# Four dense PSUM banks and another order of work in a conditioned transformer block

**Profile.** One profiled execution on the slowest core, in us unless ns is written; L12 is line 12 of the kernel. 1 busy time (PEld: TensorE's weight loads), 2 busy tenths in 40 slices (PEclk: granted clock), 3 DMA queues, 4 the chain that ended last, 5 costly groups with the idle time before them and its releaser, 6 DMA issues.

```text
span 755.3 us, 20582 instructions
## 1 busy us (share of the span) xinstructions
PE 684.5 (91%) x8518; PEld 626.7 (83%) x8518; DVE 525.7 (70%) x1127; ACT 349.5 (46%) x601; POOL 299.7 (40%) x381
## 2 busy tenths in 40 slices
PE   6879898998989899898998989899898998989897
PEld 5769796988979798797978979798797988979787
DVE  5554967768587776957767587776958767696643
ACT  3554724536263362725436263362625436263443
POOL 1022524345342534524354352534524354352422
PEclk9989999999999999999999999999999999999999
DMA  8521001020100202001020100202001020100101
GB/s 276 160 71 48 11 16 56 0 69 0 42 28 0 69 0 69 0 18 51 0 69 0 42 28 0 69 0 69 0 26 43 0 69 0 50 19 0 57 2 43
DMA packets 30145, 29.69 MB, mean 39 GB/s; under 512 B 4784, under 2 KB 28272, under 8 KB 30128
## 3 DMA queue, kind: packets, MB, share of 16 engines
q1 hardware_dynamic: 30128, 29.44, 12.7%
HBM read 25.11 MB, written 4.33 MB: 39 GB/s over the span
## 4 chain that ended last, share of the span: by engine, by line
DVE 33%; PE 25%; POOL 14%; ACT 11%; issue 8%; DMA 6%; SPq 4%; DVEq 0%; POOLq 0%; ACTq 0%
PE dense L310 20%; DVE probs_t L863 9%; DMA x_ln<-in_x_dram 5%; POOL g_lo L1122 5%; DVE probs L781 5%; DVE row_max L776 4%; ACT gelu L621 3%; PE att L310 3%; DVE h_lo L835 3%; DVE h L818 3%; POOL y_buf L1114 3%; ACT L621 3%; POOL y_buf L1112 2%; DVE row_sum L787 2%; SPq L230 2%
## 5 line engine op out<-in xcount | busy, mean ns | idle before, releaser
L863 DVE STREAM_TRANSPOSE probs_t<-probs 32x256 f32<-32x256 f32 x448 | 195.4, 436 | 7.3
L310 PE MATMUL dense<-h_hi,wqkv_hi 128*128 128x256 f32 x512 | 149.7, 292 | 13.0 <-ACT gelu L621 7.9
L310 PE MATMUL dense<-h_lo,wqkv_hi 128*128 128x256 f32 x512 | 145.8, 285 | 0.0
L310 PE MATMUL dense<-h_hi,wqkv_lo 128*128 128x256 f32 x512 | 145.6, 284 | 0.0
L589 ACT ACTIVATE qk<-dense 128x512 f32<-128x512 f32 x128 | 74.6, 595 | 133.8 <-PE dense L310 133.8
L310 PEld LDWEIGHTS dense<-h_hi,wqkv_hi 128*128 128x128 f32 x512 | 99.0, 193 | 18.0 <-ACT gelu L621 10.7
L1098 POOL TENSOR_TENSOR probs<-probs,row_inv 128x512 f32<-128x512 f32 x64 | 66.5, 1051 | 90.8 <-DVE row_inv L789 90.8
L1112 POOL TENSOR_TENSOR y_buf<-y_buf,gate 128x256 f32<-128x256 f32 x31 | 22.7, 733 | 193.8 <-DVE y_buf L876 193.8
L310 PEld LDWEIGHTS dense<-h_lo,wqkv_hi 128*128 128x128 f32 x512 | 99.2, 194 | 0.0
L310 PEld LDWEIGHTS dense<-h_hi,wqkv_lo 128*128 128x128 f32 x512 | 99.1, 194 | 0.0
L871 DVE TENSOR_TENSOR att_lo<-att,att_hi 128x512 fp32r<-128x512 f32 x64 | 41.4, 686 | 75.4 <-ACT att_hi L589 75.4
(11 more groups left out here) (99 smaller groups left out, 1630.7 us busy)
## 6 DMA issues: line engine op xcount, KB each, us to landing
gate<-gate_rows SPq DMA_DIRECT2D x64, 128.0 KB, 3.1
x_ln<-in_x_dram SPq DMA_DIRECT2D x16, 256.0 KB, 2.8
x_res<-in_x_dram SPq DMA_DIRECT2D x16, 256.0 KB, 2.7
out_dram<-y_buf SPq DMA_DIRECT2D x15, 256.0 KB, 2.2
gelu<-in_L_cond_W_dram SPq DMA_DIRECT2D x5, 256.0 KB, 2.6
qk<-in_L_cond_W_mod_dram SPq DMA_DIRECT2D x2, 512.0 KB, 6.2
v<-in_L_cond_W_qkv_dram SPq DMA_DIRECT2D x1, 1024.0 KB, 7.9
probs<-in_L_cond_W_qkv_dram SPq DMA_DIRECT2D x1, 1024.0 KB, 8.6
```

The lines of the kernel that those rows point to most:

```text
L310: return nc.tensor.matmul(ps, a, b, start=start, stop=stop)
L863: last = nc.vector.transpose(dst, src[part * BLOCK:(part + 1) * BLOCK, :, c:c + BLOCK])
```

**Old kernel.**

| | before |
|---|---|
| time, median of 3 runs | 758.4 us (758.1 to 758.56) |
| profiled execution: its own time / its span | 757.21 us / 755.3 us |
| TensorE busy (matmul) | 684.5 us, 91% |
| VectorE busy | 525.7 us, 70% |
| ScalarE busy | 349.5 us, 46% |
| GpSimd busy | 299.7 us, 40% |
| a low half of a gelu on GpSimd (line 1122) | 1291 ns, 56 of them |
| x_ln loads, issue to landing | 16, 256 KB each, 2.8 us |

**Reference program.**

```python
mod = silu(c) @ W_mod + b_mod
sh_msa, sc_msa, g_msa, sh_mlp, sc_mlp, g_mlp = jnp.split(mod, 6, axis=-1)
x = x + g_msa * _attention(_modulate(_layernorm(x), sh_msa, sc_msa), W_qkv, W_out, b_out)
x = x + g_mlp * _ff(_modulate(_layernorm(x), sh_mlp, sc_mlp), W1, b1, W2, b2)
# _modulate(x, shift, scale) = x * (1 + scale) + shift;  _ff = gelu(x @ W1 + b1) @ W2 + b2
# _attention: qkv = x @ W_qkv; softmax(q k^T / 8) v per sequence and head; @ W_out + b_out
```

**Change tried.** The dense banks are four instead of three, dealt out in the order of the units. `pt_ps` goes; the transposed probabilities of the first and last step go into the score banks, after the maxima have been subtracted. x of step s+2 is loaded in step s, behind the residual's load. TensorE makes the scores of tile 1 before the values of tile 1, and q/k products 0 and 1 between the two halves of the first feed-forward product. ScalarE, VectorE and GpSimd follow in their orders; h2 is scaled and shifted before h1, and VectorE makes the low halves of gelus 2 and 3, which GpSimd made before.

```diff
-BANK = {"v0": 0, "v1": 1, "ln1t": 2, "ln2t": 0, "v2": 1, "v3": 2, "ff1_0": 0, "ff1_1": 1, "ff1_2": 2, "ff1_3": 0,
-        "qk0": 1, "qk1": 2, "qk2": 0, "qk3": 1, "qk4": 2, "qk5": 0, "ff2_0": 1, "ff2_1": 2, "o0": 0, "qk6": 1,
-        "o1": 2, "qk7": 1}
...
+DENSE = 4
+UNITS = ["v0", "v1", "ln1t", "ln2t", "v2", "v3", "ff1_0", "ff1_1", "qk0", "qk1", "ff1_2", "ff1_3", "qk2", "qk3", "qk4",
+         "qk5", "ff2_0", "ff2_1", "o0", "qk6", "o1", "qk7"]
+BANK = {unit: i % DENSE for i, unit in enumerate(UNITS)}
...
-        dense = [ctx.enter_context(nc.psum_tensor(f"dense{i}", [P, 2, TOK], F32)) for i in range(3)]
+        dense = [ctx.enter_context(nc.psum_tensor(f"dense{i}", [P, 2, TOK], F32)) for i in range(DENSE)]
-        pt_ps = ctx.enter_context(nc.psum_tensor("probs_t_ps", [P, HALF], F32))
...
# SyncE, step
-                if has_next:
-                    load_x(s + 1 if isinstance(s, int) else sp.snap(s + 1), nxt)
                 load_res(s, this)
+                if more:
+                    load_x(sp.snap(s + 2), Turn(None, nxt.made))
                 finish(s - 1 if isinstance(s, int) else sp.snap(s - 1), prev)
...
# TensorE, transpose_probs (first and last step)
-                if n == 0:
-                    hold(pe, pt_made[3], this.before)
-                else:
-                    pe.wait_ge(pt_made[n - 1], this.made)
+                pe.wait_ge(sub_made[2 + half], this.made)
+                if t == 1:
+                    pe.wait_ge(pt_made[half], this.made)
...
# TensorE, step
                 rows1_transposed(nxt)
                 rows2_transposed(prev)
+                scores(1, this)
                 values(2, this)
-                scores(1, this)
                 values(3, this)
-                for u in range(4):
-                    ff1(u, prev)
-                for u in range(6):
+                ff1(0, prev)
+                ff1(1, prev)
+                project_qk(0, nxt)
+                project_qk(1, nxt)
+                ff1(2, prev)
+                ff1(3, prev)
+                for u in range(2, 6):
                     project_qk(u, nxt)
                 attend(0, this)
...
# ScalarE, step (new order)
+                take_v(0, this)
+                exp(0, 0, this)
+                take_v(1, this)
+                exp(0, 1, this)
+                high_part(h2_hi, h2, h2_made, h2_hi_made, prev.made)
                 exp(1, 0, this)
+                take_v(2, this)
+                take_v(3, this)
                 high_part(h1_hi, h1, h1_made, h1_hi_made, nxt.made)
                 exp(1, 1, this)
+                gelus(0, prev)
+                gelu_high(0, prev)
+                gelus(1, prev)
+                gelu_high(1, prev)
                 take_qk(0, nxt)
                 take_qk(1, nxt)
+                gelus(2, prev)
+                gelu_high(2, prev)
+                gelus(3, prev)
+                gelu_high(3, prev)
+                for u in range(2, 6):
                     take_qk(u, nxt)
...
# VectorE, step
                 ln1_rows(nxt)
+                ln2_rows(1, prev)
                 maxima(0, 0, this)
-                ln2_rows(1, prev)
                 subtract(0, 0, this)
                 maxima(0, 1, this)
                 subtract(0, 1, this)
+                scale2(dve.snap(s - 1), prev)
                 scale1(dve.snap(s + 1), nxt)
-                scale2(dve.snap(s - 1), prev)
-                sums(0, 0, this)
-                sums(0, 1, this)
                 maxima(1, 0, this)
                 subtract(1, 0, this)
                 h2_low(prev)
+                sums(0, 0, this)
                 maxima(1, 1, this)
                 subtract(1, 1, this)
                 h1_low(nxt)
+                sums(0, 1, this)
                 sums(1, 0, this)
                 sums(1, 1, this)
                 transpose_probs(0, range(0, 4), this)
+                gelu_low(2, prev)
+                gelu_low(3, prev)
                 transpose_probs(1, range(0, 1), this)
...
# GpSimd, step
                 ln2_root(1, prev)
+                shift2(pool.snap(s - 1), prev)
                 shift1(pool.snap(s + 1), nxt)
-                shift2(pool.snap(s - 1), prev)
                 normalise_probs(0, 0, this)
                 normalise_probs(0, 1, this)
+                gelu_low(0, prev)
                 normalise_probs(1, 0, this)
-                gelu_low(0, prev)
+                gelu_low(1, prev)
                 normalise_probs(1, 1, this)
-                for u in range(1, 4):
-                    gelu_low(u, prev)
```

More of the change, by code:

```diff
@@ L28 @@
 SH1, SC1, SH2, SC2 = range(4)
-BANK = {"v0": 0, "v1": 1, "ln1t": 2, "ln2t": 0, "v2": 1, "v3": 2, "ff1_0": 0, "ff1_1": 1, "ff1_2": 2, "ff1_3": 0,
-        "qk0": 1, "qk1": 2, "qk2": 0, "qk3": 1, "qk4": 2, "qk5": 0, "ff2_0": 1, "ff2_1": 2, "o0": 0, "qk6": 1,
-        "o1": 2, "qk7": 1}
-END_BANK = {"ln2t": 1, "ff1_0": 2, "ff1_1": 0, "ff1_2": 1, "ff1_3": 2, "ff2_0": 0, "ff2_1": 1}
-LAST_BANK = {"o0": 1, "o1": 0, "ff2_0": 2, "ff2_1": 0}
+DENSE = 4
+UNITS = ["v0", "v1", "ln1t", "ln2t", "v2", "v3", "ff1_0", "ff1_1", "qk0", "qk1", "ff1_2", "ff1_3", "qk2", "qk3", "qk4",
+         "qk5", "ff2_0", "ff2_1", "o0", "qk6", "o1", "qk7"]
+BANK = {unit: i % DENSE for i, unit in enumerate(UNITS)}
+LAST_BANK = {"o0": 0, "o1": 1, "ff2_0": 2, "ff2_1": 3}
+END_BANK = {"ln2t": 0, "ff1_0": 1, "ff1_1": 2, "ff1_2": 3, "ff1_3": 0, "ff2_0": 1, "ff2_1": 2}
 class Turn:
@@ L273, in _, with step @@
                 load_small(i)
-            def step(s, has_next=True):
+            load_x(2, Turn(3, 2))
+            def step(s, more=True):
                 prev, this, nxt = turns(sp, s)
-                if has_next:
-                    load_x(s + 1 if isinstance(s, int) else sp.snap(s + 1), nxt)
                 load_res(s, this)
+                if more:
+                    load_x(sp.snap(s + 2), Turn(None, nxt.made))
                 finish(s - 1 if isinstance(s, int) else sp.snap(s - 1), prev)
                 load_gate(gate2, 1, s, gate2_in)
-            with sp.Fori(1, STEPS - 1) as s:
+            with sp.Fori(1, STEPS - 2) as s:
                 step(s)
-            step(STEPS - 1, has_next=False)
+            step(STEPS - 2, more=False)
+            step(STEPS - 1, more=False)
             for t in range(TILES):
@@ L388, in transpose_probs @@
                 n = 2 * t + half
-                if n == 0:
-                    hold(pe, pt_made[3], this.before)
-                else:
-                    pe.wait_ge(pt_made[n - 1], this.made)
+                pe.wait_ge(sub_made[2 + half], this.made)
+                if t == 1:
+                    pe.wait_ge(pt_made[half], this.made)
                 pe.wait_ge(norm_made[n], this.made)
                 for i in range(HP):
-                    last = nc.tensor.transpose(pt_ps[:, i * P:(i + 1) * P], probs[:, t, half, i * P:(i + 1) * P], ident[:, :])
+                    last = nc.tensor.transpose(s_ps[half][:, i * P:(i + 1) * P], probs[:, t, half, i * P:(i + 1) * P], ident[:, :])
                 last.then_inc(pt_done[n], 1)
@@ L449, in left_by_step @@
                 drained[BANK["o0"]], drained[BANK["o1"]] = (o_biased[0], prev.made), (o_biased[1], prev.made)
-                drained[BANK["qk7"]] = (qk_made[7], this.made)
+                drained[BANK["qk6"]], drained[BANK["qk7"]] = (qk_made[6], this.made), (qk_made[7], this.made)
             def first_step():
@@ L455, in first_step @@
                 values(0, this)
+                pe.wait_ge(mod_made, 4)
                 scores(0, this)
@@ L460, in first_step @@
                 values(3, this)
-                pe.wait_ge(mod_made, 4)
+                scores(1, this)
                 pe.wait_ge(gates_made, 1)
+                project_qk(0, nxt)
+                project_qk(1, nxt)
                 transpose_probs(0, 0, this)
-                scores(1, this)
                 transpose_probs(0, 1, this)
-                project_qk(0, nxt)
+                project_qk(2, nxt)
                 attend(0, this)
-                project_qk(1, nxt)
+                project_qk(3, nxt)
                 transpose_probs(1, 0, this)
-                project_qk(2, nxt)
                 transpose_probs(1, 1, this)
-                project_qk(3, nxt)
+                project_qk(4, nxt)
                 attend(1, this)
-                project_qk(4, nxt)
+                project_qk(5, nxt)
                 split(OUT_PARTS)
                 project_out(0, this)
-                for u in range(5, 7):
-                    project_qk(u, nxt)
+                project_qk(6, nxt)
                 project_out(1, this)
@@ L517, in last_step @@
                 values(3, this)
+                ff1(0, prev)
                 transpose_probs(0, 0, this)
-                ff1(0, prev)
                 transpose_probs(0, 1, this)
@@ L522, in last_step @@
                 attend(0, this)
+                ff1(2, prev)
                 transpose_probs(1, 0, this)
-                ff1(2, prev)
```

(81 more changed lines are left out.)

**Estimate beforehand.** TensorE, busy 41.86 us of each 45.36 us step, left 3.5 us to win. Terms of 0.8, 1.3 and 0.6 us made 2.7, less 0.2, net 2.5 x 14 = 35: 758.4 - 35 = 723 us, range 711 to 738.

**Effect.** The edit saved 7.4% of the run time.

| | before | after |
|---|---|---|
| time, median of 4 runs each | 758.25 us (757.83 to 758.56) | 701.82 us (701.46 to 702.32) |
| ratio to before | | 0.9257, 95% interval 0.9241 to 0.9273 |
| span of the profiled execution | 755.3 us | 700.5 us |
| mean loop period, from the starts of `values(0)` in steps 1 and 15 | 45.10 us | 41.58 us |

The account below looks back on a forecast made before the run.

Parts of the forecast that it names:

- the charge of 0.2 us a step against them: Second attention product: VectorE's two gelu remainders taken from GpSimd, with twelve transposes of 5.40 us behind them, cost 0.2 us.
- The idle 3.5 us are all that can be won in a step: Loop: TensorE is busy 41.86 of each 45.36 us, so only the idle 3.5 us can be won.
- The three terms: Loop, per step: 0.8 us for x, 1.3 us for the low half of h2, 0.6 us for gelus, together 2.7 us.
- 0.8 us for x: Second scores: four banks, scores ahead of values and x lying ready let TensorE go on earlier; taken as 0.8 us.
- 1.3 us for the low half of h2: Ahead of the first feed-forward product: TensorE's 1.3 us wait should go whole.
- 0.6 us for the gelus: Feed-forward stage: four q/k products behind the first two feed-forward products give gelus and h1 time, winning 0.6 us.
- The 1.0 us wait for a value copy: Loop: TensorE waits 1.0 us for a value copy that must free its bank; the change touches this wait.
- The reason given for the low half of h2: Scale, shift and high half of h2 come ahead of h1's, and two value products fill the time: 1.3 us.
- The fourth bank: With four banks and second scores ahead of values, TensorE goes on once VectorE has subtracted the first scores' maxima.
- The feared wait of 2 us for the last gelus: Before the second tile's transposes: VectorE waits about 2 us, plus 1.3 us new work; about 767 us; slower 0.06.
- First and last step at zero: First and last step: the change's effect was left at zero.

**Why the prediction missed.**

The change took the kernel from 758.25 to 701.82 us; 723 had been forecast, with a range of 711 to 738. Three steps of the forecast failed. The three waits taken away in the loop were sized too small, 2.7 us a step where 3.5 were won; the charge of 0.2 us a step against them was not paid; and the stretch up to the first pass of the loop, put at nothing, came out 5.9 us shorter. The waits named were the right ones; of the reasons given for their going, two held only in part.

**The main cause** is that TensorE, which ends the time, no longer waits for VectorE and ScalarE at three places of the loop. Each was taken out or put back on the chip. Loading x a step ahead, alone in the old kernel, shortened the loop from 45.10 to 44.14 us on average and the kernel from 758.4 to 743.78 us: 0.96 us a step. Putting back only VectorE's two row sums ahead of the second maxima, in the new kernel, lengthened the loop from 41.53 to 43.08 us, and the kernel to 725.4: 1.55 us a step. Putting back three banks together with the old q/k order lengthened it to 42.56 us, and the kernel to 716.47: 1.03 us a step. The three make 3.54 us, and the loop gained 45.10 - 41.58 = 3.52. That they meet so closely is in part luck, for they come from different kernels. In the mean over 14 steps x alone shortened the stretch from the layer-norm transposes to the next product by 0.91 us, while the whole change left 0.52 of that, since the second scores now wait 0.8 us there; the stretch up to the first feed-forward product gained 1.71 us where the sums cost 1.49, and the one of feed-forward and q/k 1.26 where 1.03 came back. Neither the place of the second scores nor that of h2 ahead of h1 was taken back by itself.

**"The idle 3.5 us are all that can be won in a step": wrong.** The bound came from the window's busy time, 41.86 of 45.36 us. After the change the same matmuls are busy 40.46 us in 41.53: idle time fell by 2.4 us, and busy time by 1.4. In the mean of the 14 steps 3.37 us were idle, 3.52 were won, and 1.10 are still idle: that the gain came out close to the bound is chance. The lines around a gelu wait in the kernel before show why:

```profile
404.04 0.19 PEld L310 LDWEIGHTS dense<-h_hi,w_hi 128*128 128x128 f32 x1 [0.22 <-ACT gelu L621]
...
408.31 0.28 PE L310 MATMUL dense<-h_lo,wqkv_hi 128*128 128x256 f32 x1
408.43 0.28 PE L310 MATMUL dense<-h_hi,wqkv_lo 128*128 128x256 f32 x1
409.26 0.39 PE L310 MATMUL dense<-h_hi,wqkv_hi 128*128 128x256 f32 x1 [0.56 <-ACT gelu L621]
409.49 0.28 PE L310 MATMUL dense<-h_lo,wqkv_hi 128*128 128x256 f32 x1
```

A matmul of 256 columns counts as busy for 0.28 us though the next can start 0.12 us after it, so the first 0.16 us of every gap is booked as busy; and the second matmul behind a gap starts 0.20 to 0.23 us after the first instead of 0.12. A wait of 0.56 us for a gelu thus cost 0.83 - 0.12 = 0.71 us from start to start, and 0.1 us more at the restart. The Trainium skill, "Perfetto Trace Analysis", section "Identifying the Most-Contended Engine", says that matmul busy time is not a good measure of how close a kernel is to its roofline, because matmuls are pipelined. The trace agrees that it is no good measure, with 1.4 us of busy time in that period that was no work.

**The three terms**, taken from the waits view as 0.8 us for x, 1.3 us for the low half of h2 and 0.6 us for the gelus, came out as 0.96, 1.55 and 1.03 us, together 0.84 us a step more, 11.8 us of the kernel. The last was the furthest off: besides the tail and the restart, the waits view of TensorE's matmuls did not list a second, shorter gelu wait, which only its weight loads showed (0.22 us at 404.04 in the lines above; the matmuls around it start 0.30 us apart instead of 0.12). The gelus were late in the first place because ScalarE waited 0.75 us for GpSimd's low half of gelu 1 before it could start gelu 3. The 1.0 us wait for a value copy was counted with x and the new order; x ahead alone brought it to 0.4 us, and the order, not the bank, did the rest, for none is left with three banks.

**The reason given for the low half of h2 was half right.** Forecast were the new order of scale and shift and two value products that fill the time. With all that in place, the wait came back whole, 1.34 us, once VectorE's sums of tile 0 stood ahead of the second maxima again. So in this order of work the wait goes only if VectorE does the low half before those sums; it then also starts before GpSimd normalises, and takes 0.74 us instead of the 1.37 of the kernel before:

```profile
396.73 2.04 POOL L1098 TENSOR_TENSOR probs<-probs,row_inv 128x512 f32<-128x512 f32 x2
...
397.96 1.37 DVE L835 TENSOR_TENSOR h_lo<-h,h_hi 128x512 fp32r<-128x512 f32 x1
...
399.47 0.36 PE L310 MATMUL dense<-h_hi,w_hi 128*128 128x256 f32 x1 [1.33 <-DVE h_lo L835]
```

Whether the late sums would do without the new order of scale and shift was not tried.

**The fourth bank was named first, and was not needed in the loop.** With three banks and the new order the loop ran at 41.63 us; with four banks and the old q/k order at the new kernel's 41.53. Only without both did the gelu wait return. Taking the bank alone out cost 6 us (707.95 against 701.82), of which the loop accounts for 0.10 us a step, 1.4 us; the rest lies ahead of the first step and in the last.

**The charge of 0.2 us for the gelu remainders on VectorE** was not paid: the second attention product waits 0.28 us, as it did before. The feared wait of 2 us for the last gelus did not come: VectorE's two subtractions follow its transposes with no idle time. Their move from GpSimd was not tried by itself, but by itself it does not take the gelu wait away: with the move in place, and three banks and the old q/k order put back, that wait was there again at 0.6 us.

**"First and last step at zero": wrong.** From the start of the trace to the first product of step 1 (`values(0)`) took 71.70 us before and 65.84 after, 5.9 us less; the last step and what follows took 0.4 us more (in that execution the granted clock fell to 0.50 for about 3 us there, behind a wait of 2.15 us for the low half of h2). In step 0 alone 4.7 us went, of them 4.0 because the first q/k product, which waits for the low half of h1, starts 12.30 instead of 16.29 us behind `values(0)`. VectorE makes that low half behind the maxima of the second scores, and these scores start 7.50 instead of 10.37 us behind `values(0)`; the second half of those maxima with its subtraction, and the low halves of two weights, no longer stand ahead of it. Part of the other 0.7 us is the clock: behind that wait TensorE worked at a granted clock of 0.50 from 47.7 to 52.3 us before, 4.6 us, and from 42.5 to 45.7 us after, 3.2 us. Step 0 takes 35.58 us after the change; with three banks it is as short (35.08 us), and with x ahead alone as long as before (40.47 against 40.31), so the order did it; which line of it was not tried. The other 1.1 us lie ahead of step 0, and are not shown to be the change's: with the two sums of the loop put back, and the code ahead of step 0 the same, step 0 began 1.6 us later (31.83 against 30.27).

The miss in one sum, over the profiled spans (755.3 - 700.5 = 54.8 us): 14 x 2.5 = 35 forecast, 14 x 1.02 = 14.3 by terms that were too small and a charge that was not paid, 5.5 at the ends, together 54.8.

**An effect that nobody forecast** came up when the load of x alone was put back in the new kernel: 737.35 us, 2.5 us lost if shared out over the 14 steps (2.0 in the profiled execution, the fastest), where 0.96 had been won in the old one. The new order makes the second scores wait for the last subtraction of the first softmax, so that the late x shows there as 1.98 us of idle time, 1.2 more than with x ahead; and behind that gap TensorE often ran at half its clock, 1.6 us more in such a step (8 of 14). The order and the early load need each other.

**What to carry to other kernels.**

Price a stall of a pipelined TensorE from the start of the last matmul before it to a settled pace behind it, and set it against the same stage at full pace; idle time from a waits view was short by a sixth (1.3 against 1.55 us) to two fifths (0.6 against 1.03, where a second wait showed on the weight loads alone) here. Where engines work in order, look for what stands ahead of the instruction that releases the bottleneck: two row sums that nobody was waiting for cost 1.55 us a step, where a PSUM bank taken out cost 0.10. With two cures for one wait, here a bank and an order, taking out one tells little (0.10 us a step and nothing), taking out both tells what they are worth (1.03): try all three.

**What the hardware showed.**

After an idle gap of 1.9 to 2.0 us TensorE's granted clock fell to 0.50 for about 3 us in 8 of 14 periods, soon after the matmuls resumed (at 423.9 us behind a gap that ended at 422.55), though the clock was at 1.00 and the engine busy ahead of the gap; after the loop's gaps of 0.8, 1.0 and 1.3 us it stayed at 1.00. The gap alone does not decide: one of 1.98 us passed without a fall (ending at 553.88 us) and one of 1.88 us did not (466.75). The Trainium skill, "TensorE: Matmul & The Clock Gate", section "Part 1: The HAM clock gate", has a gate with two levels, 1.2 and 2.4 GHz, set by how busy the engine has been of late; the granted 0.50 and the pace of 0.43 against 0.23 us fit its two levels.

VectorE's subtraction of two SBUF tiles, 128x512, took 0.68 to 0.70 us alone. It took 0.74 to 0.76 us when GpSimd, working on SBUF tiles, had 0.2 us of its work left as it began, 0.85 us when 0.3 us were left, and 1.37 to 1.40 us when GpSimd had 0.82 to 0.86 us left. The Trainium skill, "SBUF — State Buffer", section "Who interferes with whom", says that a VectorE instruction with two SBUF inputs and a GpSimd instruction that reads SBUF lock each other out of a shared port. The trace agrees, with up to 0.7 us that it adds.
